# The last four sequences as two pairs, and a place of its own for every side step, in an audio tower of two layers

**Profiler page.** One profiled execution on the slowest core, in us unless ns is written; L12 is line 12 of the kernel. 1 busy time (PEld: TensorE's weight loads), 2 busy tenths in 40 slices (PEclk: granted clock), 3 DMA queues, 4 the chain that ended last, 5 costly groups with the idle time before them and its releaser, 6 DMA issues. The chain is left out here.

```text
span 841.6 us, 13363 instructions
## 1 busy us (share of the span) xinstructions
PE 678.8 (81%) x4346; PEld 577.1 (69%) x4346; DVE 500.9 (60%) x1195; ACT 392.4 (47%) x1041; POOL 213.2 (25%) x390
## 2 busy tenths in 40 slices
PE   0889579888888896999999999999899989561433
PEld 0666478777877785899989989878777877440311
DVE  5798346658777772233481358554965487458552
ACT  2453156556776674443332263438234653352132
POOL 1388534345544442154200100100001000101010
PEclk9999889979999998999999999999999999785555
DMA  8000321210000000300000000000000000000000
GB/s 284 0 1 2 118 61 38 80 23 14 19 13 12 12 7 10 99 1 1 2 1 1 0 1 1 1 2 1 0 1 19 1 1 1 19 0 0 0 20 19
DMA packets 29861, 18.62 MB, mean 22 GB/s; under 512 B 23408, under 2 KB 27760, under 8 KB 29424
## 3 DMA queue, kind: packets, MB, share of 16 engines
q1 hardware_dynamic: 29808, 17.95, 7.5%
HBM read 16.37 MB, written 1.57 MB: 21 GB/s over the span
## 5 line engine op out<-in xcount | busy, mean ns | idle before, releaser
L449 PE MATMUL PS<-WD,G 128*128 128x192 f32 x960 | 173.7, 336 | 9.0 <-ACT G L973 9.0
L449 PEld LDWEIGHTS PS<-WD,G 128*128 128x128 f32 x960 | 162.5, 196 | 12.8 <-ACT G L973 10.2
L449 PE MATMUL PS<-X,WU 128*128 128x512 f32 x600 | 151.3, 409 | 7.4 <-DVE H L1138 4.0
L973 ACT ACTIVATE G<-PS,cols 128x512 f32<-128x512 f32 x120 | 82.8, 690 | 132.5 <-PE PS L449 132.5
L449 PEld LDWEIGHTS PS<-X,WU 128*128 128x128 f32 x600 | 114.4, 193 | 35.7 <-issue 7.9
L1940 POOL TENSOR_SCALAR rsF<-rsF 128x1 f32<-128x1 f32 x16 | 5.0, 311 | 251.6 <-ACT q2F L1083 251.6
L944 ACT ACTIVATE E<-PS,nmC 128x128 f32<-128x128 f32 x192 | 67.2, 385 | 1.2 <-DVE nmC L1337 1.1
L1138 DVE SCALAR_TENSOR_TENSOR thF<-thF,PS 128x512 f32<-128x512 f32 x16 | 11.0, 687 | 82.6 <-ACT thF L1076 82.6
L1791 POOL TENSOR_TENSOR WU<-raw,WU 128x240 f32 (+1 forms) x32 | 36.9, 1154 | 87.2 <-ACT WU L852 87.2
L1138 DVE SCALAR_TENSOR_TENSOR cv<-x,cols,cv 128x512 f32<-128x512 f32 x80 | 45.6, 644 | 4.9 <-ACT cv L862 4.9
L449 PE MATMUL PS<-cv,wpw 128*128 128x256 f32 x128 | 30.6, 395 | 20.8 <-POOL cv L1827 20.8
(11 more groups left out here) (259 smaller groups left out, 1405.3 us busy)
## 6 DMA issues: line engine op xcount, KB each, us to landing
raw<-in_w_ffn SPq DMA_DIRECT2D x32, 120.0 KB, 2.6
WD<-in_w_ffn SPq DMA_DIRECT2D x1, 2880.0 KB, 10.2
x<-in_x0b SPq DMA_DIRECT2D x1, 1572.0 KB, 8.2
out<-H SPq DMA_DIRECT2D x4, 384.0 KB, 2.6
rows<-in_rows SPq DMA_DIRECT2D x1, 1314.0 KB, 10.6
MIX<-in_w_in SPq DMA_DIRECT2D x1, 1024.0 KB, 4.8
x<-in_x1b SPq DMA_DIRECT2D x1, 786.0 KB, 10.1
x<-in_x0a SPq DMA_DIRECT2D x1, 524.0 KB, 3.4
```

The costliest lines, as they stand in the source:

```text
L449: return nc.tensor.matmul(o, l, r, start=start, stop=stop, **kw)
L973: act.activation(q["G"][:, m, :], up_bank(m), ACT.Gelu, bias=cols[:, HB + w * HCH + m:HB + w * HCH + m + 1]).then_inc(s["gelu"], 1)
```

**Starting point.**

| | before |
|---|---|
| median of 3 runs | 843.36 us |
| profiled execution, its own time | 843.38 us |
| its span | 841.6 us |
| PE busy | 678.8 us (81%) |
| DVE busy | 500.9 us (60%) |
| ACT busy | 392.4 us (47%) |
| POOL busy | 213.2 us (25%) |

**Reference program.**

```python
# experts: every expert is computed for every position
for e in range(4):
    he = gelu(xm @ exp_w1[e] + exp_b1[e])        # 192 -> 768
    oe = he @ exp_w2[e] + exp_b2[e]              # 768 -> 192
    moe_out = moe_out + comb[..., e:e + 1] * oe
h = h + x + moe_out
# recurrent stage on z = layernorm(h): three mixes, three projections, a scan over 128 positions
k = (z * mix_k + z_prev * (1 - mix_k)) @ Wk.T    # v and r alike; r = sigmoid(...)
m_out = max(mx, kt + u)                          # per position, carry (num, den, mx)
out = (exp(mx - m_out) * num + exp(kt + u - m_out) * vt) / (exp(mx - m_out) * den + exp(kt + u - m_out))
h = h + (r * out) @ Wo.T
# quantized stage on layernorm(h): rmsnorm, round to 8 bits, 192 -> 1024, silu(gate) * up, again, 512 -> 192
h = h + bitlinear(silu(gate) * up, w_out, g_out)
```

**Patch.** Units become uneven: twelve full ones as before and, for the last four sequences, eight of two sequences each. The first pair goes through its four experts before the second pair does, and each pair has its own recurrent and quantized group (`GROUPS`). A half unit has up chunks of 256 columns and two down rows. Time is counted in ticks, 320 for a full unit and 160 for a half one, and each side step has its own tick for each group or sequence; the order on every engine is thus a new one, all through the experts. The banks of the last pair's recurrent stage are the experts' down banks, 4 and 5. Before, the last four sequences had two sets of `up` and `gate` banks; now all have one. The preparation of the quantized weights gets places of its own too (`W_AT`). Some waits are added for the new order.

```diff
-SLOTS = 10
-WINDOW = SLOTS * NEXP
-E_AT = dict(stats=4, rstd=4, norm=6, twice=6, turn=8, zT=9, mix_k=10, mix_v=11, mix_r=12, k=12, ...)
-F_AT = dict(stats=32, rstd=32, gain=32, amax=33, mults=34, base=35, step=10, round=0, turn=1, qT=2, ...)
-F_LAST = dict(F_AT, base=36, step=5, qT=1, up=2, th=2, gate=3, sq=3, gain2=3, pow=3, scale2=8, ...)
+SUB = 32
+UNIT = 10 * SUB
+WINDOW = UNIT * NEXP
+HALF = UNIT // 2
+FULL = NG * NEXP
+NUNITS = FULL + 2 * NEXP
+GROUPS = ((0, 4), (4, 4), (8, 4), (12, 2), (14, 2))
+NGROUPS = len(GROUPS)
+E_AT = dict(stats=(1397, 2864, 3984, 4516, 5152), norm=(1585, 2866, 3991, 4559, 5168),
...
+            parts=(2232, 3510, 4315, 5077, 5244), den=(2235, 3514, 4464, 5104, 5252),
...
+            k=(1768, 2984, 4107, 4868, 5120), v=(1960, 3240, 4178, 4883, 5124), r=(2088, 3368, 4242, 4983, 5128),
...
+F_AT = dict(turn=(2525, 2731, 2750, 2781, 3935, 3966, 4092, 4127, 4882, 4895, 5055, 5096, 5136, 5148, 5176, 5184),
...
+            gate=(2872, 2877, 2922, 3197, 4146, 4157, 4308, 4784, 4955, 5112, 5176, 5220, 5280, 5316, 5340, 5360),
...
+            scale2=(2876, 2891, 3242, 3571, 4152, 4306, 4583, 4953, 5107, 5172, 5216, 5272, 5320, 5336, 5356, 5376),
...
+            add=(3236, 3554, 3878, 4153, 4567, 4952, 4957, 5164, 5208, 5264, 5304, 5324, 5352, 5372, 5384, 5388),
...
+def unit_at(at):
+    f = NG + at // UNIT
+    if f < FULL:
+        return f, at % UNIT
+    at -= UNIT * (FULL - NG)
+    return min(FULL + at // HALF, NUNITS), at % HALF if at < HALF * (NUNITS - FULL) else at - HALF * (NUNITS - FULL)
+
+def unit_rows(f):
+    if f < FULL:
+        return (f - NG) // NEXP * GB, GB, (f - NG) % NEXP
+    k, e = divmod(f - FULL, NEXP)
+    return B - GB + 2 * k, 2, e
...
-            if b < B - GB:
-                return PS[:, {"turn": 3, "up": 0, "gate": 1, "turn2": 2, "down": 2}[what], :]
-            return PS[:, {"turn": 3, "up": b % 2 * 4, "gate": b % 2 * 4 + 1, "turn2": 2, "down": 6}[what], :]
+            return PS[:, {"turn": 3, "up": 0, "gate": 1, "turn2": 2, "down": 2 if b < B - GB else 6}[what], :]
...
-            def up_chunk(f, g, w, m):
+            def up_chunk(f, b, size, w, m):
                 wh, wl = w_up(w, 0), w_up(w, 1)
                 done(pe, "gelu", f * HCH + m - 1)
...
-                o, k = up_bank(m), slice(m * 128, m * 128 + 128)
-                mm(o, wh[:, 0, k], x_part("XH", g), True, False)
...
+                o, k = up_bank(m)[:, 0:size * T], slice(m * 128, m * 128 + 128)
+                xh, xl, xs = (x_rows(n, b, size) for n in ("XH", "XL", "XS"))
+                mm(o, wh[:, 0, k], xh, True, False)
...
             def f_up(b):
                 done(pe, "f_qT", b + 1)
-                done(pe, "f_y", b if b <= B - GB else b - 1)
-                if b == B - GB + 1:
-                    done(pe, "down_read", GB * NG * (NEXP + 1))
+                done(pe, "f_y", b)
...
-            for at in range(SLOTS, LAST_SLOT):
-                g, e, i = at // WINDOW, at % WINDOW // SLOTS, at % SLOTS
-                if g < NG:
...
+            for at in range(UNIT, LAST_TICK):
+                if (step := up_step(at)) is not None:
+                    f, m = step
+                    b, n, e = unit_rows(f)
+                    up_chunk(f, b, n, 1 + e, m)
+                if (step := down_step(at)) is not None:
+                    f, t = step
+                    down_rows(f, 1 + unit_rows(f)[2], t)
                 beside(at)
```

More of the change, by code:

```diff
@@ L72 @@
[L72 to L95, removed]
@@ new lines, with step_at, f_slot @@
+W_AT = dict(consts=0, sums=624, means=639, scales=717, round=743, clip=778)
+def step_at(table, name, at):
+    return table[name].index(at) if at in table[name] else None
+LAST_TICK = 1 + max(max(x) for table in (E_AT, F_GROUP_AT, F_AT) for x in table.values())
+def f_slot(b):
+    g = min(b // GB, NG - 1) + b // (B - 2)
+    return g, b - GROUPS[g][0]
+def unit_at(at):
[4 more added lines that the diff above has]
+    return min(FULL + at // HALF, NUNITS), at % HALF if at < HALF * (NUNITS - FULL) else at - HALF * (NUNITS - FULL)
@@ new lines, in unit_rows, with rows_until, up_step, down_step @@
+def unit_rows(f):
[3 more added lines that the diff above has]
+    return B - GB + 2 * k, 2, e
+def rows_until(f):
+    return GB * min(f, FULL) + 2 * max(f - FULL, 0)
+def up_step(at):
+    f, r = unit_at(at)
+    each = SUB if f < FULL else SUB // 2
+    return (f, r // each) if f < NUNITS and r % each == 0 and r < HCH * each else None
+def down_step(at):
+    f, r = unit_at(at)
+    r -= HCH * (SUB if f < FULL else SUB // 2)
+    return (f, r // SUB) if f < NUNITS and r >= 0 and r % SUB == 0 else None
@@ L102, with read_step @@
+def read_step(at):
+    f, r = unit_at(at)
+    return (f - 1, r // SUB) if f > NG and r % SUB == 0 and r < SUB * unit_rows(f - 1)[1] else None
 class Unit:
@@ L327, in audio_tower, with kind, both, e_banks @@
         KIND = (slice(0, GB), slice(GB, NB6))
+        PAIR = (slice(2, GB), slice(GB, GB + 1))
+        def kind(g):
+            return KIND if GROUPS[g][1] == GB else PAIR
+        def both(g):
+            return slice(kind(g)[0].start, kind(g)[1].stop)
+        def e_banks(g):
+            k = 6 if g < NGROUPS - 1 else 4
+            return PS[:, k, :], PS[:, k + 1, :]
         block = ctx.enter_context(nc.Block())
@@ L439, in _ @@
             load(rawO, "w_out", "in_F")
[L441 to L445, removed]
+            for b, n in GROUPS:
+                sp.wait_ge(s["o_ready"], b + n)
+                sp.dma_start(out[b:b + n].rearrange("b t c -> t b c"), H[:, b:b + n, :]).then_inc(s["stored"], 16)
+            sp.wait_ge(s["stored"], 16 * NGROUPS)
         def mm(o, l, r, start, stop, **kw):
@@ L728, in e_turn @@
             def e_turn(g):
-                done(pe, "e_normed", GB * (g + 1))
+                (b, n), (b0, b1) = GROUPS[g], e_banks(g)
+                done(pe, "e_normed", b + n)
                 pe.wait_ge(s["f_prep"], 4)
[L731 to L735, removed]
+                if g < NGROUPS - 1:
+                    done(pe, "e_added", b)
+                else:
+                    done(pe, "down_read", rows_until(NUNITS))
+                for t in range(n):
+                    pe.transpose(b0[:, t * T:(t + 1) * T], e_["zn"][t][:, 0:128], ident[:, :])
+                for t in range(n):
+                    last = pe.transpose(b1[:, t * T:(t + 1) * T], e_["zn"][t][:, 128:256], ident[:, :])
                 last.then_inc(s["e_turned"], 1)
@@ L740, in e_project @@
                 w, x = e_["w"][n], e_["mx"][n]
+                size, c0 = GROUPS[g][1], kind(g)[0].start
                 done(pe, "e_mixed", 3 * g + j + 1)
@@ L763, in e_out, with f_turn @@
                     pe.wait_ge(s["in_Eo"], 16 * 3)
[L764 to L767, removed]
+                for t in range(size):
+                    o, half = out_bank(g, t), size // 2
+                    mm(o, e_["MX"][:, c0 + t, 1:T + 1], e_["w"]["o"][:, 0, :], True, False)
+                    last = mm(o, e_["MX"][:, c1 + t % half, 1:T + 1], e_["w"]["o"][:, 1 + t // half, :], False, True)
                 last.then_inc(s["e_out"], 1)
-            def f_turn(b, f):
+            def f_turn(b):
+                if b == 0:
+                    pe.wait_ge(s["f_weights"], 2)
+                    pe.wait_ge(s["padded"], 20)
                 issued["turn"] = b + 1
@@ L827, in beside @@
[L827 to L833, removed]
-            for at in range(SLOTS, LAST_SLOT):
-                g, e, i = at // WINDOW, at % WINDOW // SLOTS, at % SLOTS
-                if g < NG:
[L838 to L844, removed]
+                if (g := step_at(E_AT, "turn", at)) is not None:
+                    e_turn(g)
@@ new lines, in beside @@
+                if (g := step_at(E_AT, "k", at)) is not None:
+                    e_project(g, 0)
+                if (g := step_at(E_AT, "v", at)) is not None:
+                    e_project(g, 1)
+                if (g := step_at(E_AT, "r", at)) is not None:
+                    e_project(g, 2)
+                if (g := step_at(E_AT, "project", at)) is not None:
+                    e_out(g)
+                if (b := step_at(F_AT, "turn", at)) is not None:
+                    f_turn(b)
+                if (b := step_at(F_AT, "up", at)) is not None:
+                    f_up(b)
@@ new lines, in beside @@
+                if (b := step_at(F_AT, "turn2", at)) is not None:
+                    f_turn2(b)
+                if (b := step_at(F_AT, "down", at)) is not None:
+                    f_down(b)
+            for at in range(UNIT, LAST_TICK):
[6 more added lines that the diff above has]
+                    down_rows(f, 1 + unit_rows(f)[2], t)
@@ L967, in _, with gelu @@
             q = D
-            def gelu(f, w, m):
+            def gelu(f, size, w, m):
                 act.wait_ge(s["up"], f * HCH + m + 1)
                 if m == 0:
-                    done(act, "down", f * GB)
```

(198 more changed lines are left out.)

245 lines of the change are left out of this document (138 added, 107 removed).

**Effect.** The edit saved 8.6% of the run time.

The changed kernel takes 771.0 us (median of 4 runs, 769.42 to 772.53) against 843.4 us: the ratio is 0.9138, with a 95% interval of 0.9117 to 0.916. That is 72 us, over twice the 32 us forecast, and outside the range of 797 to 829.

The account below looks back on a forecast made before the run. TensorE was taken to bound the kernel up to 726 us, then a chain of latencies. The end part 42 us shorter and the experts ending 9 us later gave 843.4 - 42 + 9 = 810 us; predicted 811, range 797 to 829 us.

Parts of the forecast that it names:

- What bounds the kernel: Whole kernel: TensorE bounds it up to 726 us; the last some 115 us are a chain of latencies with no engine full.
- The experts end 9 us later: End of the experts: TensorE gets more to do before it, partly offset by better spread, so they end about 9 us later.
- a better spread of the side steps may give back 7 of the 9 us idle at the experts' end: TensorE at the experts' end: better placed side steps may recover 7 of its 9 us idle.
- The cost of half-wide chunks, 3 us: Half-wide up chunks: 256 columns take about 135 ns, so 240 such matmuls against 120 wide ones add 3 us.
- Short units cost 3 us of slack: Half units among the experts: less slack to hide Gelu and VectorE, say 3 us more.
- The recurrent stage of a pair takes 32 of 61 us, being half as wide: End part: a recurrent stage of two sequences has scans, exponentials and projections half as long, taking 32 of the 61 us.
- The quantized sequences behind it take 40 us: End part: leftover quantized sequences interleave more tightly and, with disturbance from sequences 9 to 13, take 40 us instead of 55.
- The way to the other side: New fixed side-step order: a bad neighbour costs 5 us per half unit, end part shortened only 30, giving 862 us; slower 0.04.

**Why the prediction was wrong, though its direction was right.**

The main cause of the 72 us is the new order of the side steps. With the pairs undone (the last four sequences as one group again) and the order kept the kernel took 803.0 us against 845.0 for the kernel before beside it, that is 42 us less. The pairs on top of it bring another 32 us, to 771.0. The order without pairs was not tuned for itself, so its share may be larger; pairs in the old order were not run. The prediction gave the order 7 us among the experts and a tighter interleaving at the very end, and put the rest on the pairs; that is where it failed.

- **What bounds the kernel (TensorE among the experts, a chain of latencies behind them): right.** It held before and, among the experts, holds after (286.3 of 288.1 us busy).
- **The experts end 9 us later: wrong, and the larger miss.** They end 14 us earlier, or 16 us if counted from the experts' second unit. The step that failed is the term "a better spread of the side steps may give back 7 of the 9 us idle at the experts' end". It was read from the last 50 us alone. All through the experts TensorE idled 17.7 us, of which 15.9 went. The order is what took them: with the pairs undone the full units have the same 0.2 us of idle time, where the kernel before had 7. And the term left out what follows a wait: after each of the six waits of 1.75 us or more TensorE ran at the lower clock for a while. The granted clock was 0.98 over the 208.9 us of full units and 0.95 over the 95.4 us of the last four sequences' units, and is now 1.00 in both; that is 4 and 5 us lost before, some 9 in all. Added work hid these: its busy time stayed at 286 us although, by the start-to-start times, 6 us came for half-wide chunks, about 7 for the first pair's recurrent stage and about 1 for quantized steps, where the prediction had 3. Of these 14 us the clock pays for some 9; where the rest came from stays open.
- **The cost of half-wide chunks, 3 us: mis-sized.** A matmul of 256 columns takes 146 ns from start to start, not 135, and 240 of them against 120 of 241 ns cost 6 us. The 135 didn't follow from its two figures (512 columns 241 ns, 4 columns 106): a straight line between them gives 173, and the second is one of two records of a matmul of another kind. It is small beside the rest.
- **Short units cost 3 us of slack: not so.** TensorE idles 1.6 us in all eight half units.
- **The recurrent stage of a pair takes 32 of 61 us, being half as wide: the number is right, in part by luck.** From the last expert's addition to the pair's own it is 31.9 us (711.7 to 743.6). But with the new order and four sequences it is already 49.2 instead of 61.2. Twelve of the 29 us saved are thus the order's and 17 the pair's, where the prediction put all of them down to half the width.
- **The quantized sequences behind it take 40 us: wrong, they take 25.** Of the 40 us forecast, 11 were disturbance from sequences 9 to 13. Little of it is left behind the recurrent stage: the gates of sequences 10 to 12 run inside its waits, and only that of 13 comes later. And the last sequence follows the one before it by 4.24 us, not the 6 that I took, since the next sequence's rounding and turn are done before it is needed and its first projection starts as soon as the gate frees its banks. In the kernel before, letting each of the last four run ahead of the one in front cut the spacing of the last two from 10.55 to 7.29 us and the time from 845.0 to 833.4. That the last four stood 10.55 us apart was itself true of two steps out of three; the first was 6.72.
- **The way to the other side (one bad neighbour stalls TensorE in every half unit): did not come about.** The kernel before was the one with such neighbours. ScalarE's rounding copy stood ahead of the unit's sixth Gelu and waited 3.5 us for VectorE, TensorE waited 2.75 us for the Gelu. Yet to move such neighbours away gave little. With that copy and an addition moved away the kernel took 837.8 us against 845.0, and with the output projection moved too 840.1; each time a wait came back at another step. Beneath lies a stretch of VectorE's order in which the recurrent stage's scans and reciprocals and a quantized sequence's second half fall together (20.7 of 21 us busy). Full it is in the changed kernel too, 17.9 of 18.1 us over the same scans and reciprocals, and there TensorE never stops: most of the quantized steps stand ahead of it. That the separation frees TensorE is read from the rows and not shown by a run of its own; that the order as a whole does is shown.

**What to carry to other kernels.**

Where side work rides beside the engine that bounds a kernel, add up that engine's idle time over the whole stage, together with the slow rows after each wait, before pricing a new order. A wait seen on that engine names the last step of a queue, and moving that step alone may bring the wait back at the next one: here two such moves gave 7 us and a third nothing more, where the whole new order gave 14 us in the full units alone. The busy share of the helper engine does not tell by itself, as a full VectorE stopped TensorE in one order and not in the other; look at which of its steps the bounding engine will soon need, and at what stands ahead of them. And in a chain at the end of a kernel ask for each item which of its first steps could already have been done; the spacing of the items was what could be bought there.

**What the runs showed of the hardware.**

Short waits of TensorE cost up to about twice their length. With ScalarE's rounding copy and VectorE's last addition moved in the kernel before, a wait of 3.93 us was followed by 5.49 us for the 16 records (eight matmuls) of the output projection, and another of the same length by 4.28 us; without a wait ahead they take 2.76 us in both the kernel before and the changed one. In the kernel before, waits of 1.75 and 2.75 us had the same effect on the rows after them. After the one of 1.75 us, at 620 us, the granted clock is half for a while and then full again (windows, PEclk is the third number from the end):

```profile
621.50:624.80 3.30, 3.30 (x12) 3.30 (x12) 0.00 (x0) 0.36 (x1) 0.00 (x0) 0.50 0.00 0
625.20:630.20 5.00, 5.00 (x34) 4.49 (x32) 1.18 (x2) 1.28 (x2) 0.00 (x0) 1.00 0.00 0
```

These are the engine's two clock levels, 1.2 and 2.4 GHz. The changed kernel's waits of up to 0.7 us among the experts left the clock at 1.00. The Trainium skill, page "TensorE: Matmul & The Clock Gate", section "What's actually happening", has these two states and says that the lower one is the default that activity releases; the trace agrees: the full clock stands where TensorE is kept busy (1.00 over all of the changed kernel's experts), and half of it behind the waits.

A matmul of 256 columns in the up chunks costs 146 ns and one of 512 columns 241 ns from start to start: halving the columns saves 40%, not half. These stand as one record each. The router's matmuls of 4 columns are in plain single precision and stand as two records of 106 ns each, so the two kinds can't be put on one line.
